# Attention with values as the stationary operand in four column groups, probabilities normalized ahead of their transposes, chunk order shifted

## The chip, the cores and the metric

One core of one Trainium2 chip runs the whole program. The metric is the device time of one execution in microseconds.

## What is computed

Four blocks follow one another on x of 32 sequences x 128 tokens x 512 features, all in float32. The first is a conditioned layer norm, the second a gated feed-forward with quantized weights, the third an adapter whose weights are made per sequence; the fourth is attention and a gated feed-forward, both with conditioned RMS norms. The change lies in the attention:

```python
def _attention(x, W_q, W_k, W_v, W_o):
    b, l, dm = x.shape          # 32, 128, 512
    d_head = dm // N_HEADS      # 16 heads of 32
    scale = sqrt(N_HEADS / dm)
    q = split(x @ W_q.T)
    k = split(x @ W_k.T)
    v = split(x @ W_v.T)
    attn = jax.nn.softmax(scale * jnp.einsum('bnqd,bnkd->bnqk', q, k), axis=-1)
    o = jnp.einsum('bnqk,bnkd->bnqd', attn, v)
    o = o.transpose(0, 2, 1, 3).reshape(b, l, dm)
    return o @ W_o.T
```

## The kernel before

A tile is one sequence: 128 tokens on the partitions, 512 features. The program has a preparation (`prepare`) and three stages: `phase_a` (norm and quantized feed-forward), `phase_b` (adapter, norm, attention; the change is here) and `phase_c` (last feed-forward, four tiles at a time). Each engine has one list of instructions that it works through in order; the order is written out by hand in one `body(t)` per engine, and semaphores (`wait(engine, semaphore, tile, per_tile, k)`) tie the lists together.

`phase_b` works on four tiles in one `body(t)`: n = t+1 (adapter and norm), t (projections q, k, v), v = t-1 (scores and softmax), w = t-2 (output projection and residual). The 16 heads of a tile are four chunks of four heads. For each chunk:

- `scores` (TensorE, L1133): three products into the bank `b_score`; keys stand in a matrix with zeros, so that one product serves four heads;
- `shift` (VectorE, L1037): row maximum (L1041), then subtraction (L1044); it reads `b_score`;
- `exp` (ScalarE, L937), into one of two buffers `prob`;
- `prob_transpose` (TensorE, L1144): four transposes into `b_probt`;
- `prob_out` (ScalarE, L943): copies them to `prob_t`;
- `attend` (TensorE, L1150): for each head, `prob_t` of that head (128 columns) is the stationary operand and 33 columns of values are streamed; the 33rd column is ones, so that the sum of the probabilities comes out beside the weighted sum. Each fp32 product is two passes on the chip, each with its load of weights.

Twice a tile, for eight heads, `normalize` (VectorE, L1048) takes the reciprocal of the sums (L1052) and multiplies (L1055) into `o_s`. TensorE transposes `o_s` (L1189) into the bank `b_tr`; ScalarE and VectorE split the result into a high and a low part (`o_hi` L971, `o_lo` L1070) for the output projection (L1223, three products for each of four blocks of the features, as in all projections: L136, L137, L138 in `product3`).

Other steps that the prediction names: the adapter's down product (L1180) and the ReLU on ScalarE after it (L965); its up product (L1195); `q_s` is transposed into `b_qkt` (L1200) and split by ScalarE (`q_hi`, L979) and VectorE (`q_lo`, L1082); then `k_s` is transposed into the same bank (L1207), for which TensorE waits until `q_lo` has been made (L1206), and split into `k_hi` (L996) and `k_lo` (L1091); the v projection (L1210) and its copy `v_s` (L1096). GpSimd adds x1 + bu (L909), makes the reciprocal root of the norm (L913, L915) and adds the residual (L919), which waits for VectorE's `y_alpha` (L1109), the last use of a tile's projected output. SP loads x1 and the adapter two tiles ahead. `features` in `prepare` has the only products with 32 stationary columns (L307).

On TensorE, `body(t)` runs from the transposes of x1 (L1169) to the transposes of the probabilities of chunk 3 (L1225). The first rounds interleave with the end of `phase_a`, the last three (`first_rounds`, L1277) with the begin of `phase_c`.

Of the kernel before, what the change touches and what calls it, by code (L numbers as in the profile page):

```python
# [23 lines left out]
P = 128  # L24
# [759 lines left out]
def phase_b(nc, sem, g, a, sb, block, of_a):  # L784
# [8 lines left out]
    HV = DH + 1  # L793
# [20 lines left out]
    v_s = [sb(f"v_s{i}", [P, NH, HV]) for i in range(LOOP)]  # L814
# [8 lines left out]
    inv = [sb(f"inv{i}", [P, NH // 2]) for i in range(2)]  # L823
    o_s = sb("o_s", [P, NH, DH])
# [20 lines left out]
        qt_ps kt_ps q_hi q_lo k_hi k_lo score top shifted prob probt_ps probt o_ps inv o ot_ps o_hi o_lo  # L845
# [55 lines left out]
    def _(pool):  # L901
        pool.wait_ge(s_const, 32)

        def body(t):
            n, w = t + 1, t - 2
            if n.exists:
                wait_slot(pool, s_x1, n, 2)
                wait(pool, s["x2"], n - 1, 1, 1)
                nc.gpsimd.tensor_tensor(x1_bu[:, :], x1[n.slot(2)][:, :], bu[:, :], ALU.add).then_inc(s["x1bu"], 1)  # L909
            if n.exists:  # L910
                st = stats[n.slot(LOOP)]
                wait(pool, s["ss"], n, 1, 1)
                nc.gpsimd.tensor_tensor(st[:, 1:2], st[:, 0:1], g.eps[:, 1:2], ALU.add).then_inc(s["eps"], 1)  # L913
                wait(pool, s["eps"], n, 1, 1)
                nc.gpsimd.tensor_tensor(st[:, 2:3], st[:, 1:2], g.half_neg[:, :], ALU.pow).then_inc(s["rstd"], 1)  # L915
            if w.exists:
# [8 lines left out]
        for v in v_s:  # L925
            nc.gpsimd.memset(v[:, :, DH:HV], 1.0).then_inc(s_init, 1)
# [4 lines left out]
    def _(act):  # L931
# [17 lines left out]
        def body(t, fill=lambda i: None):  # L949
# [16 lines left out]
            prob_out(v, 0)  # L966
            exp(v, 1)
            if w.exists:
                wait(act, s["ot_ps"], w, 1, 1)
                wait(act, s["y_ps"], w - 1, 1, 1)  # L970
                nc.scalar.activation(flat(o_hi[:, :, :]), b_tr[:, :], ACT.Copy).then_inc(s["o_hi"], 1)  # L971
            fill(0)
            if t.exists:
                wait(act, s["k_ps"], t, 1, 1)
                wait(act, s["kt_ps"], t - 1, 1, 1)
                nc.scalar.activation(k_s[:, :], b_k[:, :], ACT.Copy).then_inc(s["k"], 1)
                wait(act, s["qt_ps"], t, 1, 1)
# [7 lines left out]
            prob_out(v, 1)  # L985
# [13 lines left out]
            exp(v, 2)  # L999
# [12 lines left out]
            prob_out(v, 2)  # L1012
            exp(v, 3)
            fill(2)
            prob_out(v, 3)
# [10 lines left out]
        act.wait_ge(s_init, 8)  # L1026
# [4 lines left out]
    def _(dve):  # L1031
# [16 lines left out]
        def normalize(t, half):  # L1048
            if t.exists:
                o = b_o[:, 0:NH // 2 * HV].rearrange("p (h d) -> p h d", d=HV)  # L1050
                wait(dve, s["o_ps"], t, C, 2 * half + 2)
                nc.vector.reciprocal(inv[half][:, :], o[:, :, DH]).then_inc(s["inv"], 1)  # L1052
                wait(dve, s["inv"], t, 2, half + 1)
                wait(dve, s["ot_ps"], t - 1, 1, 1)
                nc.vector.tensor_tensor(o_s[:, half * 8:half * 8 + 8, :], o[:, :, 0:DH],  # L1055
                                        inv[half][:, :].unsqueeze(2).to_broadcast([P, NH // 2, DH]), ALU.mult)\
                    .then_inc(s["o"], 1)

        def body(t, fill=lambda i: None):
            n, v, w = t + 1, t - 1, t - 2  # L1060
            if t.static and t.i == 1:
                for b in range(2):
                    dve.wait_ge(of_a.stored[b], 16 * NT // 2)
            shift(v, 0)
            normalize(w, 1)
            shift(v, 1)
            fill(0)
            if w.exists:
                wait(dve, s["o_hi"], w, 1, 1)
                nc.vector.tensor_tensor(flat(o_lo[:, :, :]), b_tr[:, :], flat(o_hi[:, :, :]).bitcast(F32),  # L1070
                                        ALU.subtract).then_inc(s["o_lo"], 1)
            if n.exists:
# [5 lines left out]
            if t.static and t.i == -1:  # L1078
                weights_lo(0)
            if t.exists:  # L1080
# [4 lines left out]
            shift(v, 2)  # L1085
            fill(1)
            if t.exists:
                wait(dve, s["k_hi"], t, 1, 1)
                for r in range(HC):
# [6 lines left out]
                nc.vector.tensor_copy(v_s[t.slot(LOOP)][:, :, 0:DH], b_qv[:, :].rearrange("p (h d) -> p h d", d=DH))\  # L1096
                    .then_inc(s["v"], 1)
            normalize(v, 0)
# [15 lines left out]
        dve.wait_ge(s_init, 8)  # L1114
# [4 lines left out]
    def _(pe):  # L1119
# [24 lines left out]
        def prob_transpose(t, c):  # L1144
            if t.exists:
                wait(pe, s["prob"], t, C, c + 1)
# [3 lines left out]
        def attend(t, c):  # L1150
            if t.exists:
                if c % 2 == 0:
                    wait(pe, s["o"], t, 2, c // 2)
# [4 lines left out]
                for h in range(HC):  # L1158
                    at = (c % 2 * HC + h) * HV
                    last = nc.tensor.matmul(b_o[:, at:at + HV], prob_t[c % 2][:, h, :],  # L1160
                                            v_s[t.slot(LOOP)][:, c * HC + h, :], start=True, stop=True)
                last.then_inc(s["o_ps"], 1)

        def body(t, fill=lambda: None):
# [6 lines left out]
            attend(w, 3)  # L1171
            if t.exists:
                wait(pe, s["ada_lo"], t, 1, 1)
                wait(pe, s["v"], t - 1, 1, 1)
                project(0, t, (ada_hi, ada_lo), b_qv, s["q_ps"])
            if n.exists:
# [25 lines left out]
            prob_transpose(v, 1)  # L1202
# [21 lines left out]
            attend(v, 2)  # L1224
            prob_transpose(v, 3)  # L1225
# [9 lines left out]
def phase_c(nc, sem, g, a, sb, out, block, last):  # L1235
# [156 lines left out]
    def _(pool):  # L1392
# [30 lines left out]
        for q in range(GROUP):  # L1423
            rstd(first, q)
        for t in first_rounds:
# [268 lines left out]
```

## Time and profile before

| | us |
|---|---|
| median of 3 runs | 2980.81 (2980.51 to 2982.75) |
| profiled execution, its span | 2978.9 |
| TensorE busy, products (share of the span) | 2929.6 (98%) |
| VectorE busy | 1205.0 (40%) |
| ScalarE busy | 1023.1 (34%) |
| GpSimd busy | 497.0 (17%) |

The profiled execution's own time is its span, from the first to the last instruction. In the rows, PE is TensorE (PEld its loads of weights), DVE is VectorE, ACT is ScalarE, POOL is GpSimd; L12 is line 12 of the kernel before. Times are microseconds from the start of the span. A product's duration holds its way through the array, so that products overlap: what one costs is the distance from its start to the start of the next. The granted clock of TensorE has two levels here, 2.4 GHz (1.00) and 1.2 GHz (0.50).

### The profile page before, as it was taken

Reading aid. Unit: us, or ns where it says so; the run is one execution under the profiler, and the core shown is the slowest. Engines: PE = TensorE matmul, PEld = TensorE weight load, DVE = VectorE, ACT = ScalarE, POOL = GpSimd, SP = SyncE. Lnnn points to the kernel's source line nnn. Section 1 sums busy time; section 2 is a strip of 40 time slices with the busy share of each in tenths; the row PEclk is TensorE's granted clock in tenths of the full one; section 3 lists DMA queues with packets and bytes.
Section 4 is the critical chain, followed back from the end, with each engine's and each line's share of the span. In section 5 each row is a group of like instructions: output and inputs, shape, how many; then the busy total and the mean of one; then the engine's idle time right before and its main releaser. Section 6 shows DMA issues by size and latency. Waiting matters only on the chain.

```text
span 2978.9 us, 41513 instructions
## 1 busy us (share of the span) xinstructions
PE 2929.6 (98%) x15472; PEld 2424.7 (81%) x15472; DVE 1205.0 (40%) x1973; ACT 1023.1 (34%) x1915; POOL 497.0 (17%) x540
## 2 busy tenths in 40 slices
PE   9999999999999998999999999999999999999998
PEld 8998777777777776888888888788888888888887
DVE  4224444444444445555555555432222222222222
ACT  0012222222222226555565555542332323232321
POOL 0001211221112201111111111121221212121212
PEclk9999999999999998999999999999999999999999
DMA  9996111010000112121111111322212112112121
GB/s 391 382 385 220 33 33 31 22 32 32 32 30 23 32 51 84 54 70 54 53 53 53 61 62 61 110 75 68 68 48 76 61 58 68 54 64 75 61 75 56
DMA packets 116932, 249.25 MB, mean 84 GB/s; under 512 B 9744, under 2 KB 42512, under 8 KB 106960
## 3 DMA queue, kind: packets, MB, share of 16 engines
q1 hardware_dynamic: 116704, 247.45, 23.9%
q8 instruction: 79, 1.29, 0.2%
q14 instruction: 37, 0.30, 0.0%
q10 hardware_dynamic: 112, 0.20, 0.0%
HBM read 205.47 MB, written 42.14 MB: 83 GB/s over the span
## 4 chain that ended last, share of the span: by engine, by line
PE 82%; DVE 7%; ACT 4%; issue 3%; DMA 2%; POOL 1%; SPq 1%; ACTq 0%; DVEq 0%; POOLq 0%
PE bank L136 22%; PE bank L138 22%; PE bank L137 22%; PE bank L326 6%; PE bank L763 4%; DVE b_k_lo L1091 3%; PE bank L1122 3%; ACT b_k_hi L996 2%; DMA prepare_ring<-in_gen_t 2%; PE bank L1160 1%; PE bank L753 1%; PE bank L1180 1%; PE bank L1195 1%; DVE b_shifted L1044 1%; DVE b_top L1041 1%
## 5 line engine op out<-in xcount | busy, mean ns | idle before, releaser
L136 PE MATMUL bank<-a_up_hi,a_h_hi 128*128 128x512 f32 x1024 | 407.7, 398 | 1.3 <-DVE prepare_staged L407 0.8
L136 PE MATMUL bank<-c_u_hi,c_w_hi 128*128 128x512 f32 x1024 | 403.7, 394 | 0.0
L138 PE MATMUL bank<-c_u_hi,c_w_lo 128*128 128x512 f32 x1024 | 401.5, 392 | 0.0
L137 PE MATMUL bank<-c_u_lo,c_w_hi 128*128 128x512 f32 x1024 | 401.3, 392 | 0.0
L138 PE MATMUL bank<-a_up_hi,a_h_lo 128*128 128x512 f32 x1024 | 399.4, 390 | 0.0
L137 PE MATMUL bank<-a_up_lo,a_h_hi 128*128 128x512 f32 x1024 | 399.1, 390 | 0.0
L1520 DVE TENSOR_TENSOR c_prod<-bank,c_prod 128x512 f32<-128x512 f32 x128 | 88.6, 692 | 642.7 <-PE bank L138 642.7
L1405 POOL TENSOR_TENSOR c_d_lo<-c_d_raw,c_d_hi 128x512 fp32r<-128x512 f32 x128 | 164.9, 1288 | 778.0 <-ACT c_d_hi L1446 778.0
L626 DVE TENSOR_TENSOR a_hidden<-bank,a_gelu 128x512 f32<-128x512 f32 x128 | 88.3, 690 | 399.8 <-PE bank L138 399.8
L326 PE MATMUL bank<-prepare_cond_wide,prepare_ring 128*128 128x128 f32 (+3 forms) x2048 | 234.0, 278 | 13.7 <-DMA prepare_ring<-in_gen_t 13.6
L326 PEld LDWEIGHTS bank<-prepare_cond_wide,prepare_ring 128*128 128x128 f32 x2048 | 233.4, 195 | 15.2 <-issue 14.2
L136 PEld LDWEIGHTS bank<-a_up_hi,a_h_hi 128*128 128x128 f32 x1024 | 192.4, 188 | 43.6 <-DVE a_up_lo L619 0.9
L138 PEld LDWEIGHTS bank<-c_u_hi,c_w_lo 128*128 128x128 f32 x1024 | 192.2, 188 | 43.0
L137 PEld LDWEIGHTS bank<-c_u_lo,c_w_hi 128*128 128x128 f32 x1024 | 192.4, 188 | 41.9
L136 PEld LDWEIGHTS bank<-c_u_hi,c_w_hi 128*128 128x128 f32 x1024 | 192.3, 188 | 41.9 <-issue 0.4
L138 PEld LDWEIGHTS bank<-a_up_hi,a_h_lo 128*128 128x128 f32 x1024 | 192.2, 188 | 40.7
L1443 ACT ACTIVATE c_prod<-bank 128x512 f32<-128x512 f32 x128 | 76.6, 598 | 431.8 <-PE bank L138 430.7
L137 PEld LDWEIGHTS bank<-a_up_lo,a_h_hi 128*128 128x128 f32 x1024 | 192.4, 188 | 39.1
L566 ACT ACTIVATE a_gelu<-bank 128x512 f32<-128x512 f32 x128 | 76.1, 595 | 376.2 <-PE bank L138 376.2
L138 PE MATMUL bank<-c_d_hi,c_s_lo 128*128 128x512 f32 x512 | 199.6, 390 | 0.0
L137 PE MATMUL bank<-c_d_lo,c_s_hi 128*128 128x512 f32 x512 | 199.6, 390 | 0.0
L136 PE MATMUL bank<-c_d_hi,c_s_hi 128*128 128x512 f32 x512 | 199.6, 390 | 0.0
(191 smaller groups left out, 4764.6 us busy)
## 6 DMA issues: line engine op xcount, KB each, us to landing
prepare_ring<-in_gen_t SPq DMA_DIRECT2D x64, 1024.0 KB, 15.2
c_d_raw<-in_out_t SPq DMA_DIRECT2D x128, 256.0 KB, 2.8
gen_dram<-prepare_staged SPq DMA_DIRECT2D x8, 2048.0 KB, 19.8
a_x<-in_x SPq DMA_DIRECT2D x32, 256.0 KB, 2.7
a_shift<-row_dram SPq DMA_DIRECT2D x32, 256.0 KB, 3.4
a_raw_up_raw<-in_up_t SPq DMA_DIRECT2D x4, 2048.0 KB, 12.1
x_dram<-a_x SPq DMA_DIRECT2D x32, 256.0 KB, 2.0
b_first_adapter<-gen_dram SPq DMA_DIRECT2D x16, 512.0 KB, 3.7
```

The lines of the kernel that those rows point to most:

```text
L136: nc.tensor.matmul(out, a[0], b[0], start=first, stop=False)
L137: nc.tensor.matmul(out, a[0], b[1], start=False, stop=False)
L138: return nc.tensor.matmul(out, a[1], b[0], start=False, stop=last)
L326: done = nc.tensor.matmul(out[:, k * NT:(k + copies) * NT], ring[t.slot(RING)][:, k, :], cond_wide[:, 0:copies, :].rearrange("p w b -> p ( ...
L566: nc.scalar.activation(gelu[j % 2][:, :], gate_bank[j % 2][:, :], ACT.Gelu).then_inc(s["gelu"], 1)
L626: nc.vector.tensor_tensor(part, val_bank[j % 2][:, :], gelu[j % 2][:, :], ALU.mult)\
L763: done = nc.tensor.matmul(y_bank[:, :], hq_t[:, f, :], g.down_q[:, f, :], start=(f == 0), stop=(f == Q - 1))
L1091: last = nc.vector.tensor_tensor(k_lo[t.slot(2)][rows, :, r, :], b_qkt[rows, :].rearrange("p (c k) -> p c k", c=C), k_hi[t.slot(2)][rows, ...
L1122: last = nc.tensor.transpose(dst[:, c * P:(c + 1) * P], src[:, c * P:(c + 1) * P], g.ident[:, :])
L1405: nc.gpsimd.tensor_tensor(d_lo[j % 2][:, :], d_raw[j % 2][:, :], d_hi[j % 2][:, :].bitcast(F32), ALU.subtract).then_inc(s["d_lo"], 1)
L1443: nc.scalar.activation(prod[:, :], b_gate[:, :], ACT.Silu).then_inc(s["silu"], 1)
L1520: nc.vector.tensor_tensor(prod[:, :], b_hid[:, :], prod[:, :], ALU.mult).then_inc(s["prod"], 1)
```

## The change

In `attend` the operands are exchanged: the 32 columns of a head's values are stationary and the 128 columns of its transposed probabilities are streamed. The output of head h of a chunk goes to partitions 32h to 32h+31 of `b_o`, which is a column group of the array for each of the four heads. So `b_o` holds the output already transposed, and the transposes of `o_s` are left out. As the sums can no longer stand beside the output, VectorE sums the probabilities (`sums`: reduction and reciprocal) and GpSimd multiplies them by the reciprocal in place (`normalize`) before they are transposed. Values have no column of ones any more. The order of the chunks in the lists of all four engines moves: transposes and weighted sum of a chunk stand later, those of chunk 3 in the round after. In `phase_c` GpSimd's first roots move into the first of the three last rounds.

```diff
 # GpSimd
+        def normalize(t, c):
+            if t.exists:
+                wait(pool, s["inv"], t, C, c + 1)
+                nc.gpsimd.tensor_tensor(prob[c % 2][:, :, :], prob[c % 2][:, :, :],
+                                        inv[c % 2][:, :].unsqueeze(2).to_broadcast([P, HC, P]), ALU.mult)\
+                    .then_inc(s["norm"], 1)
+
+        def body(t, fill=lambda: None):
+            n, v, w = t + 1, t - 1, t - 2
+            normalize(w, 3)
             if n.exists:
...
                 nc.gpsimd.tensor_tensor(x1_bu[:, :], x1[n.slot(2)][:, :], bu[:, :], ALU.add).then_inc(s["x1bu"], 1)
+            normalize(v, 0)
+            normalize(v, 1)
             if n.exists:
...
+            normalize(v, 2)
+            fill()
             if w.exists:
...
 # ScalarE
                 nc.scalar.activation(down[:, :], b_row[:, 0:P], ACT.Relu, bias=bd[:, :]).then_inc(s["down"], 1)
-            prob_out(v, 0)
+            prob_out(w, 3)
             exp(v, 1)
             if w.exists:
-                wait(act, s["ot_ps"], w, 1, 1)
+                wait(act, s["o_ps"], w, C, C)
                 wait(act, s["y_ps"], w - 1, 1, 1)
-                nc.scalar.activation(flat(o_hi[:, :, :]), b_tr[:, :], ACT.Copy).then_inc(s["o_hi"], 1)
+                nc.scalar.activation(flat(o_hi[:, :, :]), b_o[:, :], ACT.Copy).then_inc(s["o_hi"], 1)
...
                 nc.scalar.activation(k_s[:, :], b_k[:, :], ACT.Copy).then_inc(s["k"], 1)
+            prob_out(v, 0)
+            if t.exists:
                 wait(act, s["qt_ps"], t, 1, 1)
...
                                      accum_out=st[:, 0:1]).then_inc(s["ss"], 1)
-            prob_out(v, 1)
+            exp(v, 2)
...
                 last.then_inc(s["k_hi"], 1)
-            exp(v, 2)
+            prob_out(v, 1)
...
             fill(1)
-            prob_out(v, 2)
             exp(v, 3)
             fill(2)
-            prob_out(v, 3)
+            prob_out(v, 2)
 # VectorE
-        def normalize(t, half):
...
+        def sums(t, c):
+            if t.exists:
+                wait(dve, s["prob"], t, C, c + 1)
+                wait(dve, s["inv"], t, C, c - 1)
+                nc.vector.tensor_reduce(total[c % 2][:, :], prob[c % 2][:, :, :], AX.X, ALU.add).then_inc(s["total"], 1)
+                wait(dve, s["total"], t, C, c + 1)
+                wait(dve, s["norm"], t, C, c - 1)
+                nc.vector.reciprocal(inv[c % 2][:, :], total[c % 2][:, :]).then_inc(s["inv"], 1)
...
+            sums(w, 3)
             shift(v, 0)
-            normalize(w, 1)
+            sums(v, 0)
             shift(v, 1)
             fill(0)
...
                                         ALU.subtract).then_inc(s["o_lo"], 1)
+            sums(v, 1)
...
                     .then_inc(s["x2"], 1)
...
+            shift(v, 2)
+            fill(1)
             if t.exists:
                 wait(dve, s["q_hi"], t, 1, 1)
...
                     .then_inc(s["q_lo"], 1)
-            shift(v, 2)
-            fill(1)
+            sums(v, 2)
...
-            normalize(v, 0)
             shift(v, 3)
 # TensorE
         def prob_transpose(t, c):
             if t.exists:
-                wait(pe, s["prob"], t, C, c + 1)
+                wait(pe, s["norm"], t, C, c + 1)
...
         def attend(t, c):
             if t.exists:
-                if c % 2 == 0:
-                    wait(pe, s["o"], t, 2, c // 2)
+                if c == 0:
+                    wait(pe, s["o_lo"], t - 1, 1, 1)
...
                 for h in range(HC):
-                    at = (c % 2 * HC + h) * HV
-                    last = nc.tensor.matmul(b_o[:, at:at + HV], prob_t[c % 2][:, h, :],
-                                            v_s[t.slot(LOOP)][:, c * HC + h, :], start=True, stop=True)
+                    head = slice((c * HC + h) * DH, (c * HC + h + 1) * DH)
+                    last = nc.tensor.matmul(b_o[h * DH:(h + 1) * DH, c * P:(c + 1) * P], v_s[t.slot(LOOP)][:, head],
+                                            prob_t[c % 2][:, h, :], start=True, stop=True)
...
             scores(v, 0)
-            attend(w, 3)
+            attend(w, 2)
...
                 project(0, t, (ada_hi, ada_lo), b_qv, s["q_ps"])
+            prob_transpose(w, 3)
...
                 last.then_inc(s["down_ps"], 1)
-            prob_transpose(v, 0)
+            attend(w, 3)
             scores(v, 1)
-            if w.exists:
-                wait(pe, s["o"], w, 2, 2)
-                if n.exists:
-                    wait(pe, s["x1t"], n, 1, 1)
-                transpose4(o_s[:, :, :].rearrange("p h d -> p (h d)"), b_tr, s["ot_ps"])
             if t.exists:
                 wait(pe, s["k"], t - 1, 1, 1)
                 project(1, t, (ada_hi, ada_lo), b_k, s["k_ps"])
+            prob_transpose(v, 0)
...
                 transpose4(q_s[:, :], b_qkt, s["qt_ps"])
             attend(v, 0)
-            prob_transpose(v, 1)
             scores(v, 2)
...
             fill()
+            prob_transpose(v, 1)
             if n.exists:
                 wait(pe, s["xn"], n, 1, 1)
-                wait(pe, s["o_lo"], w, 1, 1)
+                wait(pe, s["x1t"], n, 1, 1)
                 transpose4(x_n[:, :], b_tr, s["xnt_ps"])
             attend(v, 1)
-            prob_transpose(v, 2)
             scores(v, 3)
...
                 project(3, w, (o_hi, o_lo), b_row, s["y_ps"])
-            attend(v, 2)
-            prob_transpose(v, 3)
+            prob_transpose(v, 2)
```

## Rows read from the trace of the kernel before

**Rows 1.** Timeline, VectorE (start, duration, engine, line, operation): first and last y_alpha of 30.
```profile
1193.33 0.68 DVE L1109 TENSOR_TENSOR b_y_alpha<-bank,b_alpha 128x512 f32<-128x512 f32 x1
...
1871.62 0.68 DVE L1109 TENSOR_TENSOR b_y_alpha<-bank,b_alpha 128x512 f32<-128x512 f32 x1
```

**Rows 2.** Windows, the 29 tiles: length, busy time (count) of five engines, clock.
```profile
1193.33:1871.62 678.29, 674.11 (x4003) 574.23 (x4003) 385.22 (x643) 397.10 (x756) 95.27 (x121) 1.00 0.17 57
```

**Rows 3.** Waits in that stretch, TensorE's recurrent one: total us, times, longest.
```profile
PEld bank L1122 <- ACT b_prob L941: 7.5, 30, 0.3
```

**Rows 4.** Timeline, TensorE, a tile in the loop: output transposes, weighted sum, what follows.
```profile
1504.94 0.60 PE L1122 MATMUL bank<-keep_ident,b_o_s 128*128 128x128 f32 x4
1505.30 0.48 PE L136 MATMUL bank<-b_wt_hi,b_ada_hi 128*128 128x512 f32 x1
...
1509.45 0.98 PE L1160 MATMUL bank<-b_v_s,b_prob_t 128*128 128x33 f32 x8
1510.26 0.63 PE L1122 MATMUL bank<-keep_ident,b_prob 128*128 128x128 f32 x4
```

**Rows 5.** Timeline, TensorE: narrow stationary operands in the preparation; the down product.
```profile
23.26 0.50 PE L303 MATMUL bank<-prepare_cond,prepare_feature_w 128*128 128x32 f32 x3
23.69 0.63 PE L307 MATMUL bank<-prepare_row_w,prepare_cond 128*32 128x512 f32 x1
...
1502.91 1.05 PE L1180 MATMUL bank<-b_x_t,b_adapter 128*128 128x128 f32 x8
1503.80 0.60 PE L1122 MATMUL bank<-keep_ident,b_prob 128*128 128x128 f32 x4
```

**Rows 6.** Timeline around the transposes of k: scores of chunk 2, k, maximum, subtraction.
```profile
1511.20 0.39 PE L138 MATMUL bank<-b_k_hi,b_q_lo 128*128 128x512 f32 x1
...
1511.43 0.60 PE L1122 MATMUL bank<-keep_ident,b_k_s 128*128 128x128 f32 x4
1511.63 0.69 DVE L1041 TENSOR_REDUCE b_top<-bank 128x4 f32<-128x512 f32 x1 [0.66 <-PE bank L138]
...
1512.36 0.69 DVE L1044 TENSOR_TENSOR b_shifted<-bank,b_top 128x512 f32<-128x512 f32 x1
```

**Rows 7.** Timeline, ScalarE after the down product: ReLU, copy of transposed probabilities.
```profile
1504.00 0.37 ACT L965 ACTIVATE b_down<-bank,b_first_bd 128x128 f32<-128x128 f32 x1 [0.22 <-PE bank L1180]
...
1504.44 0.60 ACT L947 ACTIVATE b_prob_t<-bank 128x512 f32<-128x512 f32 x1
```

**Rows 8.** Timeline, last round: four transposes, copy of probabilities, weighted sum after it.
```profile
1890.26 0.60 PE L1629 MATMUL bank<-keep_ident,c_y 128*128 128x128 f32 x4
1890.46 0.60 ACT L947 ACTIVATE b_prob_t<-bank 128x512 f32<-128x512 f32 x1 [1.26 <-PE bank L1122]
...
1891.11 1.08 PE L1160 MATMUL bank<-b_v_s,b_prob_t 128*128 128x33 f32 x8 [0.25 <-ACT b_prob_t L947]
```

**Rows 9.** Timeline, GpSimd: an addition of x1 + bu, the last residual.
```profile
1157.26 1.29 POOL L909 TENSOR_TENSOR b_x_bu<-b_x,b_bu 128x512 f32<-128x512 f32 x1
...
1900.26 2.20 POOL L919 TENSOR_TENSOR b_x<-b_x,b_y_alpha 128x512 f32<-128x512 f32 x1 [8.66 <-DVE b_y_alpha L1109]
```

**Rows 10.** Timeline, TensorE, first and last rounds: gaps, x1 transposes behind one.
```profile
1164.50 1.92 PE L1160 MATMUL bank<-b_v_s,b_prob_t 128*128 128x33 f32 x8 [1.72 <-DVE b_o_s L1055]
...
1167.40 1.06 PE L1122 MATMUL bank<-keep_ident,b_x 128*128 128x128 f32 x4
...
1874.38 0.66 PE L1122 MATMUL bank<-keep_ident,b_prob 128*128 128x128 f32 x4 [1.36 <-ACT b_prob L941]
```

**Rows 11.** Windows, two stretches below full clock: columns as in rows 2.
```profile
1164.30:1174.40 10.10, 9.83 (x35) 8.73 (x36) 4.05 (x8) 2.46 (x4) 0.00 (x0) 0.50 0.01 2
...
1894.70:1898.00 3.30, 2.99 (x7) 2.41 (x8) 0.26 (x1) 0.00 (x0) 0.00 (x0) 0.50 0.00 0
```

**Rows 12.** Page, its first line.
```profile
span 2978.9 us, 41513 instructions
```

**Rows 13.** Timeline, ScalarE: the activations of ada that precede the gap.
```profile
1161.01 1.51 ACT L1004 ACTIVATE b_ada<-bank,keep_cond_f 128x128 f32<-128x128 f32 x4
```

More of the change, by code:

```diff
@@ L792, in phase_b @@
     bank = g.bank
-    HV = DH + 1
     scale = float(NH / D) ** 0.5
@@ L813, in phase_b @@
     q_s, k_s = sb("q_s", [P, D]), sb("k_s", [P, D])
-    v_s = [sb(f"v_s{i}", [P, NH, HV]) for i in range(LOOP)]
+    v_s = [sb(f"v_s{i}", [P, D]) for i in range(LOOP)]
     q_hi = [sb(f"q_hi{i}", [P, C, P], F32R) for i in range(2)]
@@ L822, in phase_b @@
     prob_t = [sb(f"prob_t{i}", [P, HC, P]) for i in range(2)]
-    inv = [sb(f"inv{i}", [P, NH // 2]) for i in range(2)]
-    o_s = sb("o_s", [P, NH, DH])
+    total = [sb(f"total{i}", [P, HC]) for i in range(2)]
+    inv = [sb(f"inv{i}", [P, HC]) for i in range(2)]
     o_hi, o_lo = sb("o_hi", [P, C, P], F32R), sb("o_lo", [P, C, P], F32R)
@@ L844, in phase_b @@
     names = """x1bu x1t_ps x1t down_ps down up_ps x2 ss rstd xn xnt_ps ada ada_hi ada_lo q_ps q k_ps k v_ps v
-        qt_ps kt_ps q_hi q_lo k_hi k_lo score top shifted prob probt_ps probt o_ps inv o ot_ps o_hi o_lo
+        qt_ps kt_ps q_hi q_lo k_hi k_lo score top shifted prob total inv norm probt_ps probt o_ps o_hi o_lo
         y_ps ya x3 eps""".split()
@@ L902, in _ @@
         pool.wait_ge(s_const, 32)
-        def body(t):
-            n, w = t + 1, t - 2
+        def normalize(t, c):
[7 more added lines that the diff above has]
+            normalize(w, 3)
             if n.exists:
@@ L924, in _ @@
                 nc.gpsimd.memset(k[:, :, :, :].bitcast(F32), 0.0).then_inc(s_init, 1)
-        for v in v_s:
-            nc.gpsimd.memset(v[:, :, DH:HV], 1.0).then_inc(s_init, 1)
         run(pool, body)
@@ L1025, in _ @@
         body(before, lambda i: i or of_a.scalar(end_of_a))
-        act.wait_ge(s_init, 8)
+        act.wait_ge(s_init, 4)
         run(act, body)
@@ L1046, in shift @@
                     .then_inc(s["shifted"], 1)
-        def normalize(t, half):
+        def sums(t, c):
             if t.exists:
[L1050 to L1057, printed above, removed]
+                wait(dve, s["prob"], t, C, c + 1)
[4 more added lines that the diff above has]
+                nc.vector.reciprocal(inv[c % 2][:, :], total[c % 2][:, :]).then_inc(s["inv"], 1)
         def body(t, fill=lambda i: None):
@@ L1069, in body @@
                 wait(dve, s["o_hi"], w, 1, 1)
-                nc.vector.tensor_tensor(flat(o_lo[:, :, :]), b_tr[:, :], flat(o_hi[:, :, :]).bitcast(F32),
+                nc.vector.tensor_tensor(flat(o_lo[:, :, :]), b_o[:, :], flat(o_hi[:, :, :]).bitcast(F32),
                                         ALU.subtract).then_inc(s["o_lo"], 1)
+            sums(v, 1)
             if n.exists:
@@ L1095, in body @@
                 wait(dve, s["v_ps"], t, 1, 1)
-                nc.vector.tensor_copy(v_s[t.slot(LOOP)][:, :, 0:DH], b_qv[:, :].rearrange("p (h d) -> p h d", d=DH))\
-                    .then_inc(s["v"], 1)
-            normalize(v, 0)
+                nc.vector.tensor_copy(v_s[t.slot(LOOP)][:, :], b_qv[:, :]).then_inc(s["v"], 1)
             shift(v, 3)
@@ L1113, in _ @@
             weights_lo(k)
-        dve.wait_ge(s_init, 8)
+        dve.wait_ge(s_init, 4)
         run(dve, body)
@@ L1421, in body, with first_rstd @@
                     rstd(n, q)
-        for q in range(GROUP):
-            rstd(first, q)
-        for t in first_rounds:
+        def first_rstd():
+            for q in range(GROUP):
+                rstd(first, q)
+        last.gpsimd(first_rounds[0], first_rstd)
+        for t in first_rounds[1:]:
             last.gpsimd(t)
```

## The prediction, as put down before the changed kernel was run

> **What bounds the kernel now.** I began with the page's engine shares: TensorE is busy almost throughout, but that is a mean over three stages, and the edit is in the middle one. There I looked for the beat. VectorE multiplies each tile's projected output once (L1109); 30 of these stand between 1193.33 and 1871.62 us, so 29 tiles took 678.29 us, 23.39 us each [rows 1]. The windows view of that stretch gives the limit: TensorE 674.11 of 678.29 us at full clock, VectorE 385.22, ScalarE 397.10, GpSimd 95.27 [rows 2]. So a tile is as long as TensorE's own list of work, and the other engines have some 10 us of slack. The waits view confirms it: in that stretch TensorE's one recurrent wait is 7.5 us in 30 pieces, 0.25 us a tile, for the exponentials of chunk 3 ahead of their transposes [rows 3]. Hence two questions: what happens to TensorE's list, and does its new order make it wait?
>
> **What is taken off TensorE.** The four transposes of the normalized output (L1189) go: their group starts at 1504.94 and the next one at 1505.30, so 0.36 us a tile [rows 4]. The 0.25 us wait goes too: transposes of chunk 3 move behind the q projection of the next round. Together 0.61 us.
>
> **The weighted sum itself.** Today a chunk is four heads, and an fp32 product takes two passes, so eight; they take 0.81 us (1509.45 to 1510.26), one per 0.10 us, which is the pace of 128-column weights [rows 4]. After the change the weights have 32 columns, but 128 columns are streamed instead of 33, so streaming is now the price. The nearest row with eight passes of 128 fp32 columns is the adapter's down product: 0.89 us (1502.91 to 1503.80) [rows 5]. That is the upper end, if the four column groups take turns; if four run side by side it is a quarter, 0.22. In the middle: the two passes of one head share a group and an order, but the first pass of head h+1 can run beside the second of head h, five slots of 0.11, 0.56 us. To this comes the change of shape. The one place with 32 stationary columns is L307: the last of three 0.11 us-spaced products begins at 23.48, the first narrow one only at 23.69, 0.21 later, so some 0.10 us more [rows 5]. No row isolates the way back; I take the same, 0.20 per group. So 0.42, 0.76 or 1.09 us against 0.81. I take no change, nearest to the middle value, and keep -0.39 to +0.28 per group, four groups a tile.
>
> The Trainium skill, "TensorEngine Tiling (Array Packing)", Key Properties, says that switching the tiling mode drains TensorE, which speaks against eight switches a tile; the row at L307 agrees. Its page "TensorE: Matmul & The Clock Gate", Part 3, gives 2.38 times for three column tiles, by which a group would be an estimated 0.37 + 0.20 = 0.57 us and the total some 30 us lower; nothing in this trace shows two column groups at once.
>
> **The order, where the change costs.** TensorE works through its list in order, so each wait is paid unless its producer is early. I laid the four in-order lists side by side and found three waits that are late in every tile.
>
> *Transposes of k.* They need q_lo (L1206). Today VectorE makes q_lo before it looks at the scores of chunk 2, so they follow the last score product at once: 1511.20, then 1511.43 [rows 6]. In the new list shift(v, 2) stands ahead of q_lo, and it needs those very scores. So after the point where TensorE could go on (1511.43): 0.20 until VectorE starts (1511.63), 0.69 maximum, 0.04, 0.69 subtraction (from 1512.36), 0.04, 0.69 for q_lo (512 columns with a subtraction, as the row before it), 0.05 back: 2.40 us. Queued behind the wait are the transposes of k and the whole v projection; everyone waiting for them (k_hi, k_lo, v) moves too. Nothing covers it.
>
> *Chunk 3's weighted sum.* It follows the down product, and its copy prob_out(w, 3) stands on ScalarE behind the ReLU, which needs that down product. TensorE could go on at 1503.80; the ReLU starts at 1504.00 (0.20 later), takes 0.37, then 0.07, the copy 0.60 (1504.44), 0.05 back: 1.29 us [rows 5, 7]. Behind it wait scores and the k projection.
>
> *Chunk 1's weighted sum.* Between the transposes of its probabilities and its use only four transposes remain. A row shows exactly this shape: TensorE could go on at 1890.26 and did four transposes, the copy ran from 1890.46 to 1891.06, and the sum started at 1891.11 [rows 8]. That is 0.85 less the 0.36 us of four transposes [rows 4]: 0.49 us.
>
> Together 4.18 us added. The other two chunks are covered: chunk 0 by the up product and the transposes of q, chunk 2 by the next tile's transposes and first scores.
>
> **VectorE, GpSimd, ScalarE, DMA.** VectorE gains four sums and four small reciprocals. With the 0.69 us of the maximum [rows 6] for each of the eight, which is surely too much for a reciprocal of four columns, and without what it loses, its 13.3 us a tile [rows 2] become 18.8, under a beat of 27. GpSimd gains four 128x512 multiplications. An addition of that size took 1.29 us, and 2.20 in the tail [rows 9], so 95.27 / 29 = 3.3 us busy [rows 2] become 8.4 to 12. Only one of the four is near the path: chunk 3's, behind the last addition of the tile before. From the start of the last output product: 0.43 to VectorE's y_alpha (as from 1511.20 to 1511.63), 0.69 for it, 0.20 to GpSimd, then 1.29 for the addition; the sum and reciprocal are done meanwhile; then 1.29 for the multiplication: 3.9 us. TensorE comes there after two transpose groups (0.72), scores (0.69), a weighted sum (0.81) and twelve products of 0.23 (2.76): 5.0 us. Covered by 1.1; were both 2.20, it is 0.7 late, and I keep 0 to 0.4 us a tile for the range. On GpSimd the addition x1 + bu now stands behind chunk 3's multiplication, and on SP the load of x1 of two tiles later behind that: a beat of slack. ScalarE keeps its number of operations. What is late next, once the three waits are in, is again TensorE.
>
> **The sum.** A tile: -0.61 + 4.18 = +3.57 us, so 23.39 becomes about 27.0. Times 29: 103.5 us. In the head the first two rounds with a softmax pay 2.89 and 3.57: +6. In the tail each chunk's chain is longer by a sum, a reciprocal and a multiplication, some 2.2 us, of which double buffers hide most: +3 (0 to 8). That is 112.5 us.
>
> **The clock.** The stretches at half clock in this stage follow gaps: TensorE waited 1.72 us until 1164.50, and from 1164.30 the windows view shows 10.1 us at 0.50; another such stretch is 3.3 us at 1894.70 [rows 10, 11]. The new gap of 2.40 us is longer, so some tiles will see half clock while the v projection runs. A stretch of 3.3 us costs half of itself, 1.65. A gap of 1.36 us (1874.38) did not do it. I take one tile in three of 31: +17 us. Bounds: none, or all, 51.
>
> The profiled span, 2978.9 [rows 12], lies 1.9 us under the median 2980.8 of the runs shown. I add 112.5 + 17 = 130 to the median: **3110 us**, 4% slower.
>
> **Rivals.**
> 1. The column groups really overlap, 0.42 us a group: -0.39 x 4 x 31 = -48 us: 3062. For it: disjoint columns and output partitions. Against: two passes of a head are a chain, and the array changes shape eight times a tile.
> 2. The change does not do what it says: groups take turns and pay the drains, +0.28 x 4 x 31 = +35: 3145.
> 3. The clock falls in every tile, +51 in place of +17: 3144. For it: 2.40 us exceeds the 1.72 us gap after which it fell.
> 4. Faster: TensorE passes over a waiting group and takes what is ready behind it. Then the v projection hides the wait of k's transposes, scores and k projection that of chunk 3, and only the 0.61 us gained remain: -19 us, 2962. It decides once a later group may start before an earlier one. Against it: at 1164.50 a weighted sum ended a 1.72 us wait [rows 10], while the next x1 transposes stood behind, ready (GpSimd had read their tile at 1157.26 [rows 9], and the ada activations that free their bank ended by 1162.52 [rows 13]), and they began at 1167.40, in order [rows 10]. And without that, even weighted sums that cost nothing (-3.24) leave 4.18 - 0.61 - 3.24 = +0.3 us a tile: the sign hangs on the waits alone.
>
> **How the numbers follow.** Chances: forecast 0.50, rival 1 0.20, rival 2 0.10, rival 3 0.14, rival 4 0.06. The range goes from rival 1 with few falls of the clock (3050) to rival 2 or 3 with GpSimd's 0.4 us on top (3145 + 12, and some of the other: 3170). About 0.2% (6 us) is what a measurement of this kernel can tell from no change. Faster by more: 0.05, rival 4. Within: 0.01. Slower: 0.94.
>
> **What would show it.** Right: the beat between VectorE's y_alpha products near 27 us; TensorE idle some 2.4 us before the transposes of k, released by q_lo, and 1.3 us before chunk 3's weighted sum, released by ScalarE's copy; no output transposes; slices below full clock in the middle stage. Wrong: those transposes following the scores at once, a weighted sum well under 0.5 us or over 1 us, or GpSimd's multiplications named as releasers of transposes.

## The result

The changed kernel took 3069.55 us (median of four runs, 3069.03 to 3070.2); beside it the kernel before took 2981.78 us (2980.51 to 2983.43). The ratio is 1.0297, with a 95% interval of 1.0282 to 1.0311: 3% slower, 89.5 us in the profiled spans. The time lies inside the range of the prediction, 40 us under the forecast of 3110 and nearest to rival 1 (3062), in which the four column groups run side by side. So the sign and its cause held, and one large term was wrong.

The page of the changed kernel, span and engines (answers to [rows 12]):

```profile
span 3068.4 us, 41679 instructions
...
PE 2908.6 (95%) x15344; PEld 2334.7 (76%) x15344; DVE 1276.1 (42%) x2101; ACT 1017.7 (33%) x1915; POOL 631.8 (21%) x664
```

Its timeline, VectorE's product of the projected output, the first and the last of 30 (answers to [rows 1]; start, duration, engine, line, operation):

```profile
1190.83 0.69 DVE L1118 TENSOR_TENSOR b_y_alpha<-bank,b_alpha 128x512 f32<-128x512 f32 x1 [0.19 <-PE bank L138]
...
1951.85 0.68 DVE L1118 TENSOR_TENSOR b_y_alpha<-bank,b_alpha 128x512 f32<-128x512 f32 x1
```

Its windows: the 29 tiles (answers to [rows 2]), the last round behind them, and between, within one tile, 17.8 us that end just ahead of a fall of the clock and the 3.4 us of that fall (length, then busy time and count of TensorE, its weight loads, VectorE, ScalarE, GpSimd, then clock, DMA share, GB/s):

```profile
1190.83:1951.85 761.02, 661.24 (x3883) 497.21 (x3882) 449.11 (x758) 392.47 (x755) 215.42 (x237) 0.96 0.15 51
1497.90:1501.30 3.40, 3.40 (x10) 2.55 (x9) 1.72 (x3) 1.59 (x3) 0.53 (x1) 0.50 0.00 0
1480.00:1497.80 17.80, 14.66 (x95) 10.88 (x94) 10.08 (x18) 8.49 (x17) 6.76 (x8) 1.00 0.27 74
1951.85:1986.66 34.81, 21.72 (x112) 14.66 (x111) 14.92 (x28) 14.62 (x32) 8.16 (x7) 0.66 0.07 23
```

The 29 tiles now take 761.02 us, 26.24 each in place of 23.39. TensorE's busy time in them fell, from 674.11 to 661.24 us, although part of the new figure was run at half clock: what grew is the time in which it stands still, from 4.2 to 99.8 us. That is 3.4 us a tile, and TensorE's waits say where:

```profile
PE bank L1131 <- DVE b_q_lo L1094: 63.7, 29, 2.2
PEld bank L1169 <- ACT b_prob_t L956: 55.8, 81, 1.1
PE bank L1169 <- ACT b_prob_t L956: 34.9, 58, 0.9
```

(Waited for, total us, times, longest. PE and PEld are the products and the weight loads of one stream, so the last two are largely one wait seen twice.) All 29 transposes of k wait 2.2 us for q_lo, and 58 weighted sums wait for ScalarE's copy.

The clock is the second part. 20 stretches of 3.4 us at 0.50 lie in this stage, each by itself, like the one shown. The stretch shown begins 1.4 us after that tile's transposes of k, which by the timeline had kept TensorE waiting from 1494.10 to 1496.46. What a tile takes at full clock is read best on TensorE itself, from its transposes of k to those of the next tile: in the steady loop that is 25.15 to 25.17 us without such a stretch and 26.70 to 26.73 with one. (Between VectorE's products single tiles without one vary from 24.98 to 25.34, so their shortest doesn't tell.) Windows of two neighbouring tiles, bounded in that way, the first with the stretch shown above:

```profile
1496.46:1523.17 26.71, 23.32 (x135) 17.50 (x135) 15.43 (x27) 13.53 (x27) 7.40 (x8) 0.94 0.15 49
1523.17:1548.33 25.16, 21.77 (x134) 16.37 (x135) 15.41 (x27) 13.56 (x27) 7.40 (x8) 1.00 0.16 52
```

The accounting, in spans: 29 tiles at full clock (25.16 - 23.39) x 29 = 51.3 us; the falls (26.24 - 25.16) x 29 = 31.3; the head -2.5 (first y_alpha at 1190.83, not 1193.33); the last round, from the 30th y_alpha to the last, 34.81 us against 27.86, +7.0; the stage behind it +2.3. The sum is 89.4 us, all but 0.1 of the difference.

The two large waits and the weighted sum in one tile, timeline of all engines (answers to [rows 4 to 7]):

```profile
1511.87 1.06 PE L1190 MATMUL bank<-b_x_t,b_first_adapter 128*128 128x128 f32 x8
...
1512.97 0.37 ACT L974 ACTIVATE b_down<-bank,b_first_bd 128x128 f32<-128x128 f32 x1 [0.73 <-PE bank L1190]
...
1513.23 0.59 ACT L956 ACTIVATE b_prob_t<-bank 128x512 f32<-128x512 f32 x1
...
1513.87 0.42 PE L1169 MATMUL bank<-b_prob_t,b_v_s 128*32 128x128 f32 x8 [0.94 <-ACT b_prob_t L956]
1514.23 0.50 PE L136 MATMUL bank<-b_k_hi,b_q_hi 128*128 128x512 f32 x1
...
1519.40 1.04 POOL L906 TENSOR_TENSOR b_prob<-b_prob,b_inv 128x512 f32<-128x512 f32 x1 [6.98 <-DVE b_inv L1065]
...
1520.57 0.40 PE L138 MATMUL bank<-b_k_hi,b_q_lo 128*128 128x512 f32 x1
...
1521.01 0.69 DVE L1051 TENSOR_REDUCE b_top<-bank 128x4 f32<-128x512 f32 x1 [0.97 <-PE bank L138]
...
1521.73 0.69 DVE L1054 TENSOR_TENSOR b_shifted<-bank,b_top 128x512 f32<-128x512 f32 x1
...
1522.34 0.68 DVE L1094 TENSOR_TENSOR b_q_lo<-bank,b_q_hi 128x512 fp32r<-128x512 f32 x1
...
1523.17 0.63 PE L1131 MATMUL bank<-keep_ident,b_k_s 128*128 128x128 f32 x4 [2.20 <-DVE b_q_lo L1094]
```

The last score product begins at 1520.57 and such products follow each other by 0.23, so TensorE could go on at 1520.80; it goes on at 1523.17, behind maximum, subtraction and q_lo on VectorE. The down product could be followed at 1512.76 (0.89 after 1511.87); the sum of chunk 3 begins at 1513.87, behind ReLU and copy on ScalarE. The weighted sum itself is over in 0.36 us (1513.87 to 1514.23), not 0.81.

### The profile page after: what moved, and what is told of

It reads as the page before. It is cut to its first block, busy times and chain, and to the rows that moved or that the text cites. A ratio compares the mean times of both kernels' runs of the same rounds, so it can differ in the third digit from the quotient of the medians.

```text
span 3068.4 us, 41679 instructions
## 1 busy us (share of the span) xinstructions
PE 2908.6 (95%) x15344; PEld 2334.7 (76%) x15344; DVE 1276.1 (42%) x2101; ACT 1017.7 (33%) x1915; POOL 631.8 (21%) x664
## 4 chain that ended last, share of the span: by engine, by line
PE 89%; DVE 4%; DMA 3%; ACT 2%; issue 2%; SPq 0%; POOL 0%; ACTq 0%; DVEq 0%; POOLq 0%
PE bank L136 24%; PE bank L138 23%; PE bank L137 23%; PE bank L326 6%; PE bank L763 4%; PE bank L1131 3%; DMA prepare_ring<-in_gen_t 2%; PE bank L1169 2%; ACT b_prob_t L956 1%; DMA c_d_raw<-in_out_t 1%; PE bank L753 1%; PE bank L1190 1%; PE bank L1201 1%; DVE b_top L1051 1%; DVE b_q_lo L1094 1%
## 5 line engine op out<-in xcount | busy, mean ns | idle before, releaser
L906 POOL TENSOR_TENSOR b_prob<-b_prob,b_inv 128x512 f32<-128x512 f32 x128 | 133.3, 1042 | 322.5 <-DVE b_inv L1065 320.9
```

The costliest lines, as they stand in the source:

```text
L906: nc.gpsimd.tensor_tensor(prob[c % 2][:, :, :], prob[c % 2][:, :, :], inv[c % 2][:, :].unsqueeze(2).to_broadcast([P, HC, P]), ALU.mult)\
```

## The experiments

What had to be told apart: whether the loss is the order of the work alone, or partly the new weighted sum; which waits cost what; whether the falls of the clock belong to the long gap; and whether the column groups really run side by side.

### 1. q_lo ahead of chunk 2's shift

```diff
-            shift(v, 2)
-            fill(1)
             if t.exists:
...
                     .then_inc(s["q_lo"], 1)
+            shift(v, 2)
+            fill(1)
```

> The changed kernel with VectorE's q_lo put back ahead of shift(v, 2). In the changed kernel's trace the transposes of k wait 2.37 us a tile for q_lo, and 20 of 29 tiles have a stretch of half clock worth some 1.65 us. Theory A (the waits add up one by one): q_lo is then ready some 0.3 us after the scores, so 2.05 us a tile come back and the falls of the clock with them: 3069.6 - 31 x 2.05 - 33 = about 2973 us. Theory B (a chain through ScalarE is next): k_hi, and behind it the copy of chunk 1's probabilities, does not come earlier, since exp(v, 2) and x_n stand ahead of it; the wait moves to chunk 1's weighted sum (0.3 becomes about 1.6 us), 0.7 us a tile come back, and the clock no longer falls: about 3015 us. Rival for the clock: it falls because of the sum of all waits, not of the long one, and the falls stay: 3048 us.

3009.85 us, 1.0098 of before (1.0082 to 1.0115), 59.7 us less than the changed kernel. The window of its 29 tiles, and from the timeline the transposes of k (two rows of a tile's start) and chunk 1's weighted sum:

```profile
1191.93:1891.46 699.53, 630.92 (x3882) 474.69 (x3880) 444.47 (x758) 383.42 (x756) 215.15 (x237) 1.00 0.16 55
```

```profile
1519.13 0.63 PE L1131 MATMUL bank<-keep_ident,b_k_s 128*128 128x128 f32 x4 [0.24 <-DVE b_q_lo L1092]
...
1521.52 2.37 ACT L1007 ACTIVATE b_k_hi<-bank 32x512 fp32r<-32x512 f32 x4
...
1523.92 0.60 ACT L956 ACTIVATE b_prob_t<-bank 128x512 f32<-128x512 f32 x1
...
1524.57 0.42 PE L1169 MATMUL bank<-b_prob_t,b_v_s 128*32 128x128 f32 x8 [1.14 <-ACT b_prob_t L956]
```

A tile is 24.12 us, and no stretch at half clock is left in the 29. The wait for q_lo fell from 2.20 to 0.24. But a tile at full clock gained only 1.04 us (25.16 to 24.12), since what had been late behind the gap came forward into another wait: ScalarE's copy of chunk 1's probabilities stands behind four copies of k_hi (2.37 us), and its sum now waits 1.14 us, where it was 0.25. The other part of the gain is the clock: the gaps left in each tile, of 0.94 and 1.14 us, were followed by no fall. The theory that foresaw this second wait (3015) came within 5 us, though it had put down 0.7 us a tile for what was 1.04; the plain subtraction of the wait (2973) fell.

### 2. Chunk 3's copy ahead of the ReLU

```diff
+            prob_out(w, 3)
             if n.exists:
...
                 nc.scalar.activation(down[:, :], b_row[:, 0:P], ACT.Relu, bias=bd[:, :]).then_inc(s["down"], 1)
-            prob_out(w, 3)
```

> The changed kernel with ScalarE's copy prob_out(w, 3) ahead of the ReLU of the down product. The trace shows TensorE waiting 1.11 us a tile for that copy. Theory: the wait goes and the gap at the transposes of k (2.37 us) and the falls of the clock stay as they are, so 29 x 1.1 = 32 us: 3038 us. Rival: the time is lost again at the next wait (up product behind a later ReLU, or k's transposes): 3070 us. On the clock: if the sum of all waits made it fall, the falls get fewer than 20.

3050.34 us, 1.0234 (1.0217 to 1.0251), 12 us above the theory. Windows of its 29 tiles and of one tile without a fall of the clock (from k's transposes to k's transposes), and waits of the 29:

```profile
1189.13:1931.37 742.24, 668.85 (x3883) 505.45 (x3882) 449.96 (x757) 392.57 (x755) 215.20 (x237) 0.94 0.15 52
1204.57:1228.72 24.15, 21.70 (x134) 16.38 (x135) 15.41 (x27) 13.48 (x27) 7.40 (x8) 1.00 0.16 55
```

```profile
PE bank L1131 <- DVE b_q_lo L1094: 63.7, 29, 2.2
...
PE bank L1169 <- ACT b_prob_t L956: 8.4, 30, 0.7
```

The one tile without a fall takes 24.15 us, 1.01 less than in the changed kernel. That is the 1.11 us wait less 0.10 for the entry into the narrow shape, which the wait had covered (the sum now starts 0.99 us after the down product, at 1219.43 after 1218.44, where 0.89 was its pace before); 30 of the 58 waits for copies remain. But the clock now falls in 28 of the 29 tiles in place of 20, and that took back some 11 us, nearly all that is missing: the falls cost (25.59 - 24.15) x 29 = 42 us here, 31 in the changed kernel. With less waiting in a tile the clock fell more often, so the total of the waits doesn't decide; the wait for q_lo, the same in both, is what both share.

### 3. The weighted sum alone, in the order of before

The narrow products of the changed kernel in the kernel before, with its order otherwise kept and without the four transposes of the output. The division by the sums is left out, so that neither VectorE's normalization nor the new one is in its time. The diff shows TensorE's two main places; the other engines' lists lose what fed or used the parts left out.

```diff
-                    last = nc.tensor.matmul(b_o[:, at:at + HV], prob_t[c % 2][:, h, :],
-                                            v_s[t.slot(LOOP)][:, c * HC + h, :], start=True, stop=True)
+                    head = slice((c * HC + h) * DH, (c * HC + h + 1) * DH)
+                    last = nc.tensor.matmul(b_o[h * DH:(h + 1) * DH, c * P:(c + 1) * P], v_s[t.slot(LOOP)][:, head],
+                                            prob_t[c % 2][:, h, :], start=True, stop=True)
...
-                transpose4(o_s[:, :, :].rearrange("p h d -> p (h d)"), b_tr, s["ot_ps"])
```

> The kernel before with the new weighted sum alone: values stationary in four column groups, output already transposed, no transposes of o, the order of the chunks as before; the division by the sums of the probabilities is left out altogether (no column of ones, no reciprocal, no multiplication). Theory (a group of eight passes takes 0.36 us in place of 0.81, and 0.36 us of transposes go): 4 x 0.45 + 0.36 = 2.16 us a tile off a TensorE that is full, 23.36 becomes 21.2, in all about 2981 - 31 x 2.16 = 2914 us. Rival (the array's change of shape costs more than the narrow sums give, or another engine bounds at once): no shorter than 2965 us.

2937.78 us, 0.9857 (0.9841 to 0.9874). Window, waits, and one weighted sum with the transposes ahead of it and behind it:

```profile
1185.27:1824.13 638.86, 621.38 (x3886) 470.17 (x3887) 353.80 (x526) 393.84 (x756) 95.67 (x121) 1.00 0.18 61
```

```profile
PEld bank L1106 <- ACT b_prob L939: 32.7, 59, 0.7
...
PE bank L1106 <- ACT b_prob L939: 16.9, 58, 0.4
```

```profile
1504.38 0.60 PE L1106 MATMUL bank<-keep_ident,b_q_s 128*128 128x128 f32 x4
1504.91 0.43 PE L1144 MATMUL bank<-b_prob_t,b_v_s 128*32 128x128 f32 x8
1505.27 0.66 PE L1106 MATMUL bank<-keep_ident,b_prob 128*128 128x128 f32 x4
```

So the weighted sum in column groups is a gain by itself: 0.36 us against 0.81, and a tile of 22.03 us, 1.36 less than before. Expected were 2.16 less. About half of the rest went into a wait that [rows 3] already showed: transposes wait for the exponentials, and their weight loads now wait 32.7 us in 59 pieces where it was 7.5 in 30, because TensorE comes there earlier. The products stand still for less, 16.9 us, and TensorE as a whole for 17.5 us (638.86 - 621.38) against 4.2, which is 0.46 us a tile more. The other half is the entry into the narrow shape, which the expectation had left out: the four transposes of q, 0.11 us from one to the next, are followed by the sum only after 0.53 us, so 0.09 too much, and four times that is 0.36 us a tile.

### 4. All four heads in one column group

The changed kernel with its four products of a chunk put into the same 32 output partitions. The heads then follow each other in one column group and chunks overwrite each other's output; all else is kept.

```diff
-                    last = nc.tensor.matmul(b_o[h * DH:(h + 1) * DH, c * P:(c + 1) * P], v_s[t.slot(LOOP)][:, head],
+                    last = nc.tensor.matmul(b_o[0:DH, h * P:(h + 1) * P], v_s[t.slot(LOOP)][:, head],
```

> The changed kernel with the outputs of all four heads of a chunk in the same column group (partitions 0 to 31, beside one another); the sums of the four chunks then overwrite one another, so the output is not the reference's. Theory (the four groups run side by side, and 128 streamed fp32 columns are 0.107 us a pass): the eight passes take turns, 0.86 us in place of 0.26, some 0.6 us more a chunk and 2.4 us a tile, about 3069.6 + 31 x 2.4 = 3144 us. Rival (the narrow weights alone make it cheap, not the four groups): 3070 us.

3134.39 us, 1.0509 (1.0492 to 1.0527). Windows (the 29 tiles; one tile without a fall, from k's transposes to k's transposes), one weighted sum and what follows it:

```profile
1198.23:2012.59 814.36, 714.50 (x3883) 556.00 (x3882) 448.77 (x758) 392.46 (x755) 215.17 (x237) 0.99 0.14 48
1244.29:1271.97 27.68, 24.29 (x134) 18.91 (x135) 15.36 (x27) 13.55 (x27) 7.38 (x8) 1.00 0.14 49
```

```profile
1507.45 1.06 PE L1169 MATMUL bank<-b_prob_t,b_v_s 128*32 128x128 f32 x8
1508.44 0.50 PE L136 MATMUL bank<-b_wt_hi,b_ada_hi 128*128 128x512 f32 x1
```

The same eight products take 0.99 us in one group and 0.36 in four, and a tile at full clock 27.68 us, 2.52 more than 25.16: four times 0.63. So the groups do run side by side, and the rival by which the shape alone sets the time (3070) fell. That a group by itself takes 0.99 us is also close to the upper bound of the prediction (1.09). By the way, the clock fell in only 7 of the 29 tiles here, at the same wait for q_lo (63.7 us in 29).

### 5. One move in the kernel before

The kernel before, with only shift(v, 2) put ahead of q_lo: no narrow products, no change in who normalizes.

```diff
+            shift(v, 2)
+            fill(1)
             if t.exists:
...
                     .then_inc(s["q_lo"], 1)
-            shift(v, 2)
-            fill(1)
```

> The kernel before with one move of the change alone: VectorE's shift(v, 2) stands ahead of q_lo. Theory: TensorE then waits some 2.4 us a tile ahead of the transposes of k, and the 0.25 us wait later in the tile is absorbed: the tile at full clock goes from 23.36 to about 25.5 us, and the clock falls in half to all of the tiles, as it does in the changed kernel after the same gap (1.6 us each): 2981 + 31 x 2.15 + 25 to 50, 3073 to 3098 us. Rival (the move is covered by slack elsewhere in the tile, the gap only replaces later waits): under 3000 us. Rival on the clock (it falls because of narrow products, not because of the gap): 3048 us, no half clock between the first and the last tile.

3082.4 us, 1.0343 (1.0325 to 1.036): this one move costs more than the whole change. Windows (the 29 tiles; one tile without a fall, from k's transposes to k's transposes) and waits:

```profile
1193.90:1969.79 775.89, 712.14 (x4003) 598.93 (x4003) 386.52 (x642) 399.28 (x755) 95.11 (x121) 0.95 0.15 50
1345.62:1371.07 25.45, 23.25 (x138) 19.65 (x139) 13.14 (x22) 13.76 (x26) 3.26 (x4) 1.00 0.14 52
```

```profile
PE bank L1122 <- DVE b_q_lo L1084: 63.8, 29, 2.2
```

A tile without a fall takes 25.45 us, 2.06 above 23.39: the gap, less the wait of [rows 3], which it covers, as expected (about 25.5). 25 stretches at half clock add up to (26.75 - 25.45) x 29 = 38 us. Both parts of the loss are there without a single narrow product. The falls come from the gap.

### 6. The changed kernel with its order mended

q_lo ahead of shift(v, 2); v's copy behind shift(v, 3); on ScalarE the copies of chunks 3, 1 and 2 ahead of the ReLU, of x_n's activation and of exp(v, 3), and exp(v, 2) behind the activation of x_n; on TensorE the transposes of chunk 1's probabilities right behind the scores of chunk 2. Nothing is left out.

```diff
+            prob_out(w, 3)
             if n.exists:
...
-            prob_out(w, 3)
...
-            exp(v, 2)
+            prob_out(v, 1)
...
+            exp(v, 2)
...
-            prob_out(v, 1)
...
+            prob_out(v, 2)
             exp(v, 3)
...
-            prob_out(v, 2)
...
             scores(v, 2)
+            prob_transpose(v, 1)
...
-            prob_transpose(v, 1)
```

> The changed kernel with the three late waits mended by order alone: q_lo ahead of shift(v, 2), v_s behind shift(v, 3) on VectorE; prob_out(w, 3) ahead of the ReLU, prob_out(v, 1) ahead of x_n, exp(v, 2) behind x_n, prob_out(v, 2) ahead of exp(v, 3) on ScalarE; the transposes of chunk 1's probabilities ahead of the transposes of k on TensorE. Laid out by hand from the durations in the changed kernel's trace: TensorE keeps waits of 0.1 (k) and 0.35 us (first scores for shift(v, 3)), a tile of about 21.6 us, no falls of the clock: 2981 - 29 x 1.76 + 5 for the tail = 2935 us. Rival (k_hi, k_lo and shift(v, 3) are the chain that bounds once the waits are mended): a tile of 22.6 us or more, 2964 us. If column groups were not worth their changes of shape, it would not get under the kernel before, 2980 us.

2935.11 us, 0.9843 (0.9827 to 0.986): 134 us less than the changed kernel, and 46 less than the kernel before, which took 2980.71 beside it. Windows (the 29 tiles; the last round) and TensorE's recurrent wait:

```profile
1188.36:1817.14 628.78, 624.74 (x3876) 474.00 (x3875) 444.36 (x758) 379.75 (x754) 214.96 (x237) 1.00 0.18 62
1817.14:1854.70 37.56, 21.99 (x107) 15.04 (x107) 15.22 (x28) 14.46 (x31) 7.69 (x7) 0.64 0.07 21
```

```profile
PEld bank L1132 <- POOL b_prob L906: 9.3, 29, 0.4
```

TensorE is busy for 624.74 of 628.78 us at full clock, as in the kernel before, with a shorter list: 21.68 us a tile. What still recurs is a wait of its weight loads for GpSimd's multiplication, 0.3 us a tile, most of it hidden behind products (TensorE stands still for 0.14 us a tile in all). The prediction had that multiplication covered, with 0 to 0.4 us kept for the range. The last round is where this version is worse than before: 37.56 us at 0.64 of the clock, against 27.86 at 0.82; the stage behind it is 2.0 us longer too (1081.46, 1079.42).

## Why the prediction was right, and where it was not

The forecast stood at +129.5 us in spans and 89.5 came. By the same terms:

| term | predicted us | measured us |
|---|---|---|
| 29 tiles at full clock | +103.5 | +51.3 |
| falls of the clock | +17 | +31.3 |
| head | +6 | -2.5 |
| last round, and behind it | +3 | +7.0 and +2.3 |

So the forecast was nearer than its terms: 52 us too much on the tiles and 8.5 on the head were in part cancelled by 14 too little on the clock and 6 on the end.

**The wait for q_lo.** Predicted 2.40 us, measured 2.37 (1520.80 to 1523.17), in each of 29 tiles. Experiment 1 took it away, experiment 5 made it in the kernel before. This step was right in place, cause and size.

**Chunk 3's sum.** Predicted 1.29, measured 1.11. The order ReLU, copy, sum held, but the copy starts 0.26 us after the ReLU starts (1512.97, 1513.23), before the ReLU's 0.37 are over. The prediction had taken 0.44 from [rows 7]; but there the copy's own transposes began only at 1503.80 [rows 5], so that 0.44 was probably their time and not ScalarE's.

**Chunk 1's sum.** Predicted 0.49. The four transposes ahead of it begin at 1474.99 and take 0.36, the sum begins at 1475.84: 0.49. Timeline of TensorE, with chunk 0's sum behind the transposes of q:

```profile
1474.99 0.60 PE L1131 MATMUL bank<-keep_ident,b_x_n 128*128 128x128 f32 x4
1475.84 0.43 PE L1169 MATMUL bank<-b_prob_t,b_v_s 128*32 128x128 f32 x8 [0.25 <-ACT b_prob_t L956]
...
1492.40 0.60 PE L1131 MATMUL bank<-keep_ident,b_q_s 128*128 128x128 f32 x4
1492.93 0.43 PE L1169 MATMUL bank<-b_prob_t,b_v_s 128*32 128x128 f32 x8
1493.29 0.50 PE L136 MATMUL bank<-b_k_hi,b_q_hi 128*128 128x512 f32 x1
```

**The weighted sum: the step that failed.** The prediction kept a group at 0.81 us, nearest to its middle value of 0.76, in which the two passes of a head share a group and an order. A group took 0.36. In the single records of the group at 1519.64 the eight passes start as two bursts of four, 7 ns from one to the next, the second burst 0.13 us behind the first. That looks like the first passes of all four heads, then the second passes, so that no head's second pass kept the next head's first one back; the records don't name the head, so this order is not shown. With the entry into the narrow shape, 0.09 us where it can be seen (four transposes of 0.11 from 1492.40 end at 1492.84, the sum starts at 1492.93), it is 0.45, beside the 0.42 of rival 1; the way back is in the 0.36. The entry is paid at two of four groups, as the other two stand behind a wait that covers it. So four groups give 4 x (0.36 - 0.81) + 2 x 0.09 = -1.62 us a tile, where 0 was put down. A tile follows: -0.61 + 2.37 + 1.11 + 0.49 - 1.62 = +1.74, measured 25.16 - 23.39 = +1.77. The bound held the value; the choice inside it was wrong. The row taken as nearest (eight passes of the down product, 0.89) was right for groups that take turns (0.99, experiment 4) and said nothing of groups side by side.

The Trainium skill, "TensorE: Matmul & The Clock Gate", Part 3, has 2.38 times for three column tiles; here four gave 0.99 / 0.36 = 2.75 times, the way back from the narrow shape included. By that page the prediction's group would have been an estimated 0.57 us, nearer to the 0.45 than what was chosen.

**The clock.** The mechanism was named (long gap, then 1.65 us per fall), and a fall costs 26.71 - 25.16 = 1.55 us. The count was off: 20 of 29 tiles, not one in three; no row of the prediction gave it, so it had kept bounds of 0 to 51. One of its readings was too simple: behind the gap of 1.36 us in [rows 10] the clock stayed at 1.00, but further gaps of 0.92 and 1.68 us followed, and from 1881.01 it was at 0.50 for 6.8 us, in the kernel before and without any gap of 2 us.

**The head and the last round.** The head gained 2.5 us where +6 was put down. Its weighted sums are cheaper too, but above all the kernel before ran at half clock there for 10.1 us, the first stretch of [rows 11], behind the wait for VectorE's old normalization [rows 10]. That wait is gone, and the head runs at full clock from there on, which the prediction had not counted. Windows from 1160.00 to the first product of the projected output, before and after:

```profile
1160.00:1193.33 33.33, 31.55 (x167) 26.98 (x165) 18.50 (x31) 17.84 (x35) 0.74 (x2) 0.85 0.00 1
1160.00:1190.83 30.83, 25.75 (x162) 19.16 (x161) 20.01 (x33) 17.65 (x35) 6.16 (x7) 1.00 0.00 1
```

The last round cost +7.0, near the upper bound of 8, and it is mostly clock: 0.66 in place of 0.82. The +2.3 behind it was not followed up.

**The other engines.** None became the bound, as said: VectorE 449.11 / 29 = 15.5 us a tile (18.8 put down), GpSimd 7.4 (8.4 to 12). GpSimd's multiplication took 1.04 us by the group of its line, under the addition's 1.29 that stood in for it:

```profile
L906 POOL TENSOR_TENSOR b_prob<-b_prob,b_inv 128x512 f32<-128x512 f32 x116 | 120.8, 1042 | 277.0 <-DVE b_inv L1065 275.5
```

It releases no transposes in the changed kernel, and does so only in experiment 6, where the waits ahead of them are gone.

**The rivals.** Rival 1's mechanism is what happened (experiment 4), and rival 2 fell with the same run. Rival 3 was half true. Rival 4, by which TensorE passes over a waiting group, fell: the full 2.2 us stands in all 29 tiles, although scores and projections stand behind it in the list. The Trainium skill, on the same page and in the same part, says that products start and end strictly in program order, and the trace agrees as far as it tells one group of products from the next.

## What to carry to other kernels

Split such a change before judging it: the narrow weighted sum, with the output's transposes gone, was worth 42 us alone (experiment 3, without any division), and the order that came with it cost more than that; with the order mended the whole gained 1.6%. Where one engine works through its list in order at 99% busy, lay the other engines' lists beside it and find, for each of its waits, what the producer does just before: one maximum and one subtraction ahead of q_lo cost 3.4% of the time. And after each wait removed, look for the next producer that is now the late one, since in experiment 1 it took back 0.9 of the 2.0 us that the removed wait promised, and in experiment 3 some 0.45 of 2.16.

## What the runs showed of the hardware

Four fp32 products with 32 stationary columns each, to four different groups of output partitions, ran side by side: eight passes in 0.36 us against 0.99 in one group, in two bursts 0.13 us apart.

Gaps of 2.2 to 2.4 us in TensorE's work, once in some 25 us, were followed by stretches of 3.4 us at 0.50 of the clock, each of which cost some 1.5 us; two gaps of 0.94 and 1.14 us in each tile (experiment 1) were followed by none. But the same gap gave 7 falls in 29 tiles in experiment 4, 20 in the changed kernel, 25 in experiment 5 and 28 in experiment 2, and in the last round of the kernel before gaps of 1.36, 0.92 and 1.68 us in a row were enough. What decides between them, the length of the tile, the work ahead of the gap or the smaller gaps beside it, was not settled: no run varied one of these alone.
